# Eight instead of seven key tiles turned by DMA in an attention stage, with the order of the remaining turns changed

### What is the reference?

```python
scores = jnp.einsum('bhqd,bhkd->bhqk', q, k) * scale      # B=4 (folded), 32 heads, 8 key groups, 256 queries, 1601 keys
scores = scores + attention_mask[:, :, :, :kv_len]
probs = jax.nn.softmax(scores.astype(jnp.float32), axis=-1).astype(q.dtype)
out = jnp.einsum('bhqk,bhkd->bhqd', probs, v)
out = out.transpose(0, 2, 1, 3).reshape(bsz, q_len, H * HD)
return out @ Wo.T
```

### What was edited?

The number of key tiles turned by DMA, ND, goes from 7 to 8, so five remain for TensorE (P_TILES), with new positions for their use (P_AT). The short tile is turned at position 0 and used at position 3. The score of the unit after next moves from position 9 to 10. The table TURN_AT no longer serves the exponentials and ScalarE's copies of halves; EXP_AT and HI_AT name their positions, and the second of the copies moves from 8 to 9. GpSimd repeats the last query tile's tail before it subtracts the halves, not after. The banks of turned tiles follow the tile's number in the unit, with a wait from FREES_BANK. In the output stage VectorE applies the inverse sums in place of GpSimd, from a ring of two in place of three; the third early multiplication and one early load move by some positions.

```diff
...
     RING = 4
     BODY = 4
     TRIPS = UNITS // BODY
-    ND = 7
+    ND = 8
     NP = NT - ND
     DW = ND * P
-    P_AT = (0, 1, 2, 5, 8, 11)
-    P_TILES = (7, 8, 9, 12, 10, 11)
+    P_AT = (0, 1, 2, 3, 8)
+    P_TILES = (8, 9, 10, 12, 11)
     TAIL_AT = P_TILES.index(NT - 1)
     D_AT = [pos for pos in range(NT) if pos not in P_AT]
-    AT = {0: 1, 3: 2, 6: 3, 9: 0}
-    TURN_AT = {2: 3, 5: 4, 8: 5, 10: 0, 11: 1, 12: 2}
-    assert NP * BODY % RING == 0 and NP * BODY % TB == 0 and KP == NT * P and len(P_AT) == NP
+    AT = {0: 1, 3: 2, 6: 3, 10: 0}
+    TURN_AT = {0: 3, 5: 4, 10: 0, 11: 1, 12: 2}
+    EXP_AT = {2: 1, 5: 2, 8: 3}
+    HI_AT = {2: 1, 9: 3}
+    FREES_BANK = (NP - TB, NP - TB, NP, TB, TB)
+    assert NP * BODY % RING == 0 and NP == 5 and TB == 3 and KP == NT * P and len(P_AT) == NP
 
     ends = [0, KP, KP + NT * HD, KP + NT * HD + 2 * QW]
     k_raw, v_raw = (raw[:, a:b] for a, b in zip(ends[:2], ends[1:3]))
...
     pT_lo = chip.at("pT_lo", [P, RING, QW], 15744, F16)
     halves = [chip.at(f"halves{s}", [P, 2 * DW], 44160 + DW * s, F16) for s in range(2)]
     pT_dma = [chip.at(f"pT_dma{s}", [P, 2 * ND, QW], place, F16) for s, place in enumerate((46976, 16768))]
-    o_sb = chip.at("o_sb", [P, 2, QW], 20352)
+    o_sb = chip.at("o_sb", [P, 2, QW], 20864)
     t_min = chip.small("t_min", [P, 2 * QT])
     t_half = chip.small("t_half", [P, 2, 2 * QT])
     p_sum = chip.small("p_sum", [P, 2 * QT])
...
     p_invT = chip.small("p_invT", [P, 32])
     low_rows = chip.small("low_rows", [P, 2])
 
-    def t_bank(m):
-
-        return psum[:, SB + m % TB, :]
+    def t_bank(n):
+
+        return psum[:, SB + n % TB, :]
 
     mask_in, k_in, q_in, v_in = (sem(name) for name in ("consts_in", "k_in", "q_in", "v_in"))
     scaled, v_scaled = sem("q_scaled"), sem("down_done")
...
                 split_body_lo(pool, *v_item(i, u), 0)
                 split_body_lo(pool, *v_item(i, u), 1)
             if pos == 9 and after:
+                repeat_tail(pool, i, u + 1, 3)
                 halves_lo_pool(pool, i, u + 1, 3)
-                repeat_tail(pool, i, u + 1, 3)
             if pos == 11 and splits_v(i, u):
                 split_tail(pool, *v_item(i, u))
             if pos == 11 and first_trip(i):
...
             m, step = NP * u + n, turn_step(i, u, n)
             act.wait_ge(pT_done, done(step))
             act.wait_ge(pv_done, done(pv_before(i, u, n)))
-            act.copy(pT_hi[:, m % RING], t_bank(m)).then_inc(pT_hi_act, 1)
+            act.copy(pT_hi[:, m % RING], t_bank(n)).then_inc(pT_hi_act, 1)
             if n == TAIL_AT:
                 for k, (to, at) in enumerate(((slice(96, 128), slice(32, 64)), (slice(96, 97), slice(64, 65)))):
                     act.wait_ge(pT_hi_act, done(scalar_step(i, u, n) + k))
...
             after = exists(i, u + 1)
             if pos in TURN_AT and exists(i, turn(u, pos)[0]):
                 split_p(i, *turn(u, pos))
-            if pos in (2, 5, 8) and after:
-                exp(act, i, u + 1, TURN_AT[pos] - 2)
+            if pos in EXP_AT and after:
+                exp(act, i, u + 1, EXP_AT[pos])
             if pos == NT - 1 and exists(i, u + 2):
                 exp(act, i, u + 2, 0)
-            if pos in (2, 8) and after:
-                halves_hi_act(act, i, u + 1, TURN_AT[pos] - 2)
+            if pos in HI_AT and after:
+                halves_hi_act(act, i, u + 1, HI_AT[pos])
             if pos == 0 and splits_kq(i, u):
                 split_kq_hi(act, *kq_item(i, u), 0)
                 split_kq_hi(act, *kq_item(i, u), 1)
...
             m, step = NP * u + n, turn_step(i, u, n)
             dve.wait_ge(pT_hi_act, done(scalar_step(i, u, n)))
             r = slice(0, 96 if n == TAIL_AT else P)
-            dve.tensor_tensor(pT_lo[r, m % RING], t_bank(m)[r], pT_hi[r, m % RING], ALU.subtract).then_inc(pT_lo_done, 1)
+            dve.tensor_tensor(pT_lo[r, m % RING], t_bank(n)[r], pT_hi[r, m % RING], ALU.subtract).then_inc(pT_lo_done, 1)
 
         def invert(i, u):
             n = QT * (u % 2)
...
 
     def tensor(pe):
         def transpose_p(i, u, n):
-            m, step, kt = NP * u + n, turn_step(i, u, n), P_TILES[n]
+            step, kt = turn_step(i, u, n), P_TILES[n]
             if n == 0:
                 pe.wait_ge(e_done, done(tile(i, u, QT - 1)))
             if n == TAIL_AT:
                 pe.wait_ge(tail_done, done(tile(i, u, QT - 1)))
-            pe.wait_ge(pT_lo_done, done(step - TB))
+            pe.wait_ge(pT_lo_done, done(step - FREES_BANK[n]))
             for j in range(QT):
-                last = pe.transpose(t_bank(m)[:, P * j:P * (j + 1)], p_sb[u % 2][:, j, P * kt:P * (kt + 1)], ident)
+                last = pe.transpose(t_bank(n)[:, P * j:P * (j + 1)], p_sb[u % 2][:, j, P * kt:P * (kt + 1)], ident)
             last.then_inc(pT_done, 1)
 
         def weigh_values(i, u, pos):
...
     LEAD = RING - 1
     EARLY = {(-2, 6): 0, (-1, 3): 1, (-1, 6): 2}
     EARLY_LOADS = (2, 6, 10)
-    EARLY_SCALED = {(-2, 4): 0, (-1, 1): 1, (-1, 5): 2}
+    EARLY_SCALED = {(-2, 4): 0, (-2, 8): 1, (-1, 1): 2}
     AHEAD_O = LEAD + 2
-    IR = 3
+    IR = 2
     w_raw = raw[:, 0:WR * 2 * D].rearrange("p (r h n) -> p r h n", r=WR, h=2)
-    inv_b = chip.at("inv_b", [P, IR, W], 50560)
+    inv_b = chip.at("inv_b", [P, IR, W], 51072)
     o_raw = raw[:, WR * 2 * D:WR * 2 * D + OR * W].rearrange("p (r n) -> p r n", r=OR)
     QUAD_AT = (AT_C, AT_C + 8 * D, AT_ABS, AT_ABS + 8 * D, AT_ABS + 16 * D, 25088, 25088 + 8 * D, 25088 + 16 * D)
     w_hi = [chip.at(f"wo_hi{c}", [P, 4, D], QUAD_AT[c], F32R) for c in range(QUADS)]
...
             load_w(sp, FIRST_AT[u, pos])
             load_o(sp, FIRST_AT[u, pos])
             load_inverse(sp, FIRST_AT[u, pos])
-        if (u, pos) == (3, 0):
+        if (u, pos) == (3, 1):
             load_o(sp, WR)
             load_inverse(sp, WR)
 
...
             pool.tensor_tensor(rstd[:, k, t:t + 1], mv[:, k, t, 1:2], chip.minus_half[:, 0:1], ALU.pow
                                ).then_inc(rstd_done[k], 1)
 
-        scale_o(pool, len(EARLY))
         for n in SLOTS:
-            if len(EARLY) < n + AHEAD_O < STEPS:
-                scale_o(pool, n + AHEAD_O)
             for t in range(TT):
                 if phase(n, t) == SUM:
                     root(0, t)
                 if phase(n, t) == EXPERT:
                     root(1, t)
 
-    def scale_o(pool, n):
-        pool.wait_ge(o_in[n % OR], 16 * (n // OR + 1))
-        pool.wait_ge(inv_in[n % IR], 16 * (n // IR + 2))
-        pool.tensor_tensor(o_raw[:, n % OR], o_raw[:, n % OR], inv_b[:, n % IR], ALU.mult).then_inc(o_scaled, 1)
+    def scale_o(eng, n):
+        eng.wait_ge(o_in[n % OR], 16 * (n // OR + 1))
+        eng.wait_ge(inv_in[n % IR], 16 * (n // IR + 2))
+        eng.tensor_tensor(o_raw[:, n % OR], o_raw[:, n % OR], inv_b[:, n % IR], ALU.mult).then_inc(o_scaled, 1)
 
     def split_hi(act, n):
         if n < JOINT:
...
 
         dve.wait_ge(consts, 4 + E)
         dve.wait_ge(o_lo_done, len(EARLY))
+        for n in range(len(EARLY), AHEAD_O + 1):
+            scale_o(dve, n)
         wait_attention_stored(dve, chip)
         for n in SLOTS:
+            if 0 < n < STEPS - AHEAD_O:
+                scale_o(dve, n + AHEAD_O)
             if len(EARLY) <= n + LEAD < STEPS:
                 split_lo(dve, n + LEAD)
             for t in range(TT):
```

### What does the profiler show before the change?

The page is one execution under the profiler, slowest core; times in us unless marked ns, Lnnn a source line. Parts: engine busy times, 40 slices in busy tenths (PEclk is TensorE's granted clock), DMA queues, the critical chain, the costliest instruction groups (busy, mean ns, idle before and its releaser), DMA issues.

```text
span 2414.6 us, 46127 instructions
## 1 busy us (share of the span) xinstructions
PE 2368.8 (98%) x12414; PEld 1661.2 (69%) x12414; DVE 1896.5 (79%) x3219; ACT 1601.2 (66%) x3248; POOL 1556.4 (64%) x1429
## 2 busy tenths in 40 slices
PE   9999999999999999999999999999999999998998
PEld 8878888888888887555555555555555555556787
DVE  5899999996865436778888888888878888885764
ACT  3187777777652556777777878787787777874221
POOL 0077877877640235877877777777777877756552
PEclk9999999999999999999999999999999999999999
DMA  6334434434364446878777777878787777769663
GB/s 232 118 104 122 129 97 121 130 99 119 119 201 136 144 148 203 188 168 185 172 188 170 189 178 187 189 171 189 171 196 182 175 189 173 189 138 298 200 193 99
DMA packets 773631, 398.45 MB, mean 165 GB/s; under 512 B 493264, under 2 KB 728912, under 8 KB 773552
## 3 DMA queue, kind: packets, MB, share of 16 engines
q1 hardware_dynamic: 773552, 397.52, 63.2%
HBM read 183.85 MB, written 96.11 MB: 116 GB/s over the span
## 4 chain that ended last, share of the span: by engine, by line
PE 73%; POOL 8%; issue 7%; DMA 4%; ACT 3%; SPq 2%; DVE 2%; POOLq 0%; ACTq 0%; DVEq 0%
PE banks L206 20%; PE banks L208 20%; PE banks L207 20%; PE banks L2586 6%; PE banks L1137 4%; POOL v_sb L830 2%; SPq L2196 1%; POOL rstd L810 1%; ACT k_sb L914 1%; PE banks L436 1%; ACT square L904 1%; DMA pT_dma<-halves 1%; POOL s_lo L827 1%; POOL c_lo L802 1%; POOL u L830 1%
## 5 line engine op out<-in xcount | busy, mean ns | idle before, releaser
L1058 DVE TENSOR_SCALAR_CACHE_REDUCE flags<-abs_s,thr 128x1376 bf16<-128x1376 f32 x256 | 403.7, 1643 | 1.1
L2521 DVE TENSOR_TENSOR pT_lo<-banks,pT_hi 128x512 f16<-128x512 f32 (+1 forms) x384 | 258.4, 685 | 170.6 <-ACT pT_hi L2440 169.3
L206 PE MATMUL banks<-k_hi,q_hi 128*128 128x416 f16 (+1 forms) x1024 | 340.5, 333 | 1.1 <-DVE t_half L2481 1.1
L208 PE MATMUL banks<-k_hi,q_lo 128*128 128x416 f16 (+1 forms) x1024 | 340.5, 332 | 0.0
L207 PE MATMUL banks<-k_lo,q_hi 128*128 128x416 f16 (+1 forms) x1024 | 340.5, 332 | 0.0
L2440 ACT CAST pT_hi<-banks 128x512 f16<-128x512 f32 x384 | 218.1, 584 | 155.0 <-PE banks L2586 153.4
L2481 DVE CUSTOM_DVE_ANT_0 p_odd<-banks,minus_mask,guard_scalars 128x832 f32<-128x832 f32 x256 | 266.1, 1076 | 0.3 <-issue 0.3
L2481 DVE CUSTOM_DVE_ANT_0 p_even<-banks,minus_mask,guard_scalars 128x832 f32<-128x832 f32 x256 | 266.0, 1076 | 0.0
L2411 ACT ACTIVATE p_even<-p_even,t_min 128x1601 f32<-128x1601 f32 x128 | 209.4, 1636 | 4.4 <-DVE t_min L2485 1.4
L2411 ACT ACTIVATE p_odd<-p_odd,t_min 128x1601 f32<-128x1601 f32 x128 | 209.1, 1634 | 1.3 <-DVE t_min L2485 0.4
L914 ACT ACTIVATE k_sb<-banks,rstd 128x128 f32<-128x128 f32 x392 | 106.7, 384 | 111.6 <-POOL rstd L810 111.6
(11 more groups left out here) (287 smaller groups left out, 6687.5 us busy)
## 6 DMA issues: line engine op xcount, KB each, us to landing
raw<-keys SPq DMA_DIRECT2D x32, 800.5 KB, 4.5
keys<-kT_sb SPq DMA_DIRECT2D x50, 512.0 KB, 4.7
values<-v_sb SPq DMA_DIRECT2D x50, 512.0 KB, 3.0
raw<-values SPq DMA_DIRECT2D x32, 768.0 KB
queries<-qT_sb SPq DMA_DIRECT2D x64, 256.0 KB, 2.7
raw<-queries SPq DMA_DIRECT2D x32, 512.0 KB, 5.2
r_sb<-query_roots SPq DMA_DIRECT2D x32, 512.0 KB, 6.4
attended<-o_sb SPq DMA_DIRECT2D x128, 128.0 KB, 1.9
```

The source lines that it names most:

```text
L206: pe.matmul(out, a_hi, b_hi, start=start, stop=False)
L208: return pe.matmul(out, a_lo, b_hi, start=False, stop=stop)
L1058: bits.done(dve.tensor_scalar(flags[:, tt % 2], abs_s[:, tt], thr[:, tt:tt + 1].bitcast(F32), 0.0, ALU.is_lt, ALU.add, accum_out=out[:, tt ...
L2521: dve.tensor_tensor(pT_lo[r, m % RING], t_bank(m)[r], pT_hi[r, m % RING], ALU.subtract).then_inc(pT_lo_done, 1)
```

### How fast was the old version?

| what | before |
|---|---|
| time, median of 3 | 2419.43 us (2418.45 to 2419.62) |
| profiled execution, own time | 2416.38 us |
| its span | 2414.6 us |
| TensorE, matmul busy | 2368.8 us, 98% |
| VectorE busy | 1896.5 us, 79% |
| ScalarE busy | 1601.2 us, 66% |
| GpSimd busy | 1556.4 us, 64% |
| DMA, share of 16 engines (main queue) | 63.2% |

### Faster or slower?

The edit cost 1.5% of the run time.

The changed kernel takes 2454.33 us (median; 2453.17 to 2456.19) against 2419.43 us: the ratio is 1.0146 with a 95% interval of 1.0128 to 1.0163, 34.9 us slower. The profiled execution's span is 2452.3 us.

What follows compares the result with a forecast made beforehand. The prediction took TensorE to bound the attention stage (199.69 and 199.64 us busy in stretches of 200 us). Its sum was 2419.4 - 28 (turns) + 6 (new waiting) = 2397 us, 8 times in 10 between 2387 and 2411 us.

Steps and rivals of the forecast that it cites:

- five turns in place of six: Attention stage, TensorE: one turn less per unit, 64 x 0.44 us = 28 us off the bounding engine.
- all on the path: Attention stage: the whole 28 us taken off TensorE was claimed to shorten the kernel.
- the estimate of 0.1 to 0.3 us of new waiting per unit: Attention stage, chain of halves, transposes, halves: new waiting in units with key copies, about 6 us over 64 units.
- the earlier exponential: ScalarE, units without key copies: second exponential up to about 1.5 us sooner, paying for most of the longer chain.
- the right wait: Attention stage: ScalarE's second copy of halves already waits 63.5 us in 42 units for the DMA transposes.
- Every transpose was taken to become 8/7 as long: Attention stage, DMA: with an eighth key tile, each transpose was claimed to take 8/7 of its time.
- the short tile at position 0 lets the exponentials come sooner: Attention stage: turning the short tile at position 0 lets ScalarE begin the second exponential up to about 1.5 us sooner.
- The output stage was counted at 0 to 2 us: Output stage: multiplications by inverse sums move from GpSimd to VectorE, 61 of 114 us busy; counted at 0 to 2 us.
- The strongest way to the other side: Attention stage: DMA engines near 0.9, loads delay transposes, each unit waits 0.6 us more than saved; near 2440 us; slower 0.11.

Runs made afterwards that it cites:

- the later copy alone: The changed kernel with ScalarE's second copy of halves moved from position 9 to 11, behind the casts of the first two turned tiles: 2451.03 us.
- the second route cut: The changed kernel with that copy at position 11 and VectorE's subtraction for the short tile ahead of the next unit's halves: 2433.31 us, 1.0057 of the kernel before.

### Why was the prediction wrong?

The forecast was 2397 us, the time 2454.3 us. The main cause: in every second unit (a unit is four query tiles of 128 rows against all keys, 64 in all) TensorE must wait for a loop beside it, and that loop grew from 18.82 to 20.18 us, while TensorE's own work in a unit, about 19 us before, shrank by 0.44 us. The loop runs from the unit's first value product over the halves, the DMA transposes, ScalarE's copy behind them, the casts and subtractions of turned tiles to the emptying of the output bank, on engines that work in order. In these units 1.8 MB of loads of keys, queries and roots stand in the DMA queue just ahead of a pair of transposes, so those land late. The loads make the loop long, but they did so before the change too: the slowest transpose landed 5.3 us behind its issue before and 5.2 us after. What the change adds is the eighth tile's longer work and a new order, and it leaves TensorE less work to hide them behind. With keys and roots cut to a sixteenth, and eight tiles kept (the products then use old keys), the loop took 18.87 us and the kernel 2419.0 us; with the transposes cut to seven tiles (the eighth tile's product then reads the seventh's), and the loads kept, 19.55 us and 2425.7 us.

- That five turns in place of six take 28 us of work off TensorE was right: a turn is 0.44 us from start to start before and after. That these 28 us are all on the path was wrong. TensorE was 99.8% busy, but in the units that load keys the bank was emptied only 0.28 us before TensorE came back for it (18.82 and 19.10 us), less than one turn. With seven tiles on the DMA and five turns on TensorE, in the new order, a unit took 19.14 us, as with six turns (19.11 us). Only with the loop shortened as well (ScalarE's second copy behind two casts, the short tile's subtraction ahead of VectorE's halves) did the seven-tile kernel fall, to 2396.0 us.
- The step that failed most is the estimate of 0.1 to 0.3 us of new waiting per unit, 6 us in all. Measured, the unit grew from 19.11 to 19.61 us although TensorE had 0.44 us less to do: 0.94 us of new waiting, 60 us in 64 units. The prediction put it into the units in which ScalarE copies keys, and let the earlier exponential pay for most of it in the others. Most of it came in the others, in which SyncE loads keys: they grew from 19.10 to 20.31 us, which with a turn less is 1.65 us of new waiting, while the units with key copies went from 19.05 to 19.01 us, 0.40 us (from 1300 to 2100 us). The prediction had named the right wait (ScalarE's copy behind the transposes, 63.5 us in 42 units; it became 111.9 us in 41) and took it for slack with room left.
- Every transpose was taken to become 8/7 as long. The median from issue to landing went from 2.9 to 3.2 us, about a tenth.
- That the short tile at position 0 lets the exponentials come sooner was right as far as ScalarE goes, but it pays for nothing in the unit that loads keys: the low halves were ready 8.40 us behind the unit's first value product (9.35 before), but SyncE issues the loads and four small stores first, and the transposes went out at 10.83 us, 9.74 before. The tile itself costs 0.2 us per unit ahead of its product at position 3 (8.1 us in 800 us), since its subtraction stands behind VectorE's halves.
- The output stage was counted at 0 to 2 us and left out of the sum. Its part alone, put on the kernel before, cost 7.8 us. In that kernel VectorE waits in order for the attended values (23.5 us from 2190 to 2310 us), the split of the weights stands behind it, and TensorE waits 10.1 us for the split, 2.1 us before. That this wait makes the cost, and not the smaller ring or the moved load, is read from the trace and not tested; and the trace places only 5.2 of the 7.8 us behind the attention stage.
- The strongest way to the other side was the DMA engines near 0.9 busy and the loads pushing the transposes back, at 2440 us, slower with a chance of 0.11. It was the right place and too small a chance, but not quite the mechanism: the engines went from 0.78 to 0.83, and the loads held a transpose up hardly longer than before.

The sum as measured: 2419.4 us, less 28 for the turns, plus 7.8 for the output stage, plus 28.6 for the eighth tile, is 2428 us. The 26 us that are left to 2454 us are the distance of the seven-tile kernel from the sum without the eighth tile (2425.7 - 2399.2); they are a rest and were not measured by themselves.

The Trainium skill, "DMA: Bandwidth & Descriptors", section "Queues, rings and completion order", says that each DMA engine consumes the descriptors of a ring in order. The trace fits this: with the loads in front some transposes landed 5.2 us behind their issue, with those loads cut down none over 3.6 us, and the median stayed at 3.2 us. It does not prove it, as loads that only took bandwidth could show the same.

What stays open: how much of the 26 us the loop of the old order would have held back as well, and how much the new order adds, since no run has five turns in the old order. The eighth tile's 28.6 us are split only in part: in the units that load keys it lengthens the loop by 0.63 us, of which 0.14 us are the longer landing of the second transpose, 0.11 us ScalarE's longer copy, and 0.38 us a later issue of the pair, whose reason stays open. And it is open whether the loads hold the transposes by their place in the queue or by the bandwidth that they take. Moving the loads behind these transposes only delayed the next ones, and the kernel took 2486.1 us.

### What carries over to other kernels?

An engine that is 99.8% busy may have a second loop beside it that is nearly as long: before work is taken off the engine, add up that loop in the unit with the most loads, compare its room with what is to be saved, and see whether what the change adds lies on it. An engine that stands in order hands a wait for a DMA to all that is behind it, so a copy that waits for a landing belongs behind the work that others need, and cutting one such route is worth little while a second is left: the later copy alone brought 3 us, together with the second route cut 21 us. The same holds for moving work to an engine with time to spare: what counts is what stands behind its first wait.

### What did the runs show of the hardware?

SyncE's time for issuing adds up: 1.24 us for one transpose of 128 x 1024, 0.37 to 0.38 us for a load of keys, queries or roots, 0.25 to 0.37 us for one small store of inverse sums. So three loads and four stores, with the gaps between them, held a ready pair of transposes back by 2.1 us (1577.89 to 1580.02). DMA engines that are 0.83 busy on average are nearly full for a while: from 1575.5 to 1587.5 us, the stretch behind the loads, they were at 0.93, while the first 2 us of the same unit, from 1569.48 us, show 0.21. In the kernel before they were as full behind the loads, 0.96 from 1596 to 1608 us, with 0.78 on average.
